# Moving the weight splits later: in the scan, and at the entry to the expert jobs

**Profile.** How to read it: one execution, slowest core, us unless ns; L and a number is a source line. 1 busy time by engine, 2 the same in 40 slices (tenths; PEclk the granted TensorE clock), 3 DMA queues, 4 the chain that set the end, 5 groups by cost and what they waited for, 6 DMA issues and landing times.

```text
span 700.8 us, 16623 instructions
## 1 busy us (share of the span) xinstructions
PE 681.5 (97%) x6940; PEld 555.7 (79%) x6940; DVE 442.5 (63%) x769; ACT 317.0 (45%) x606; POOL 305.8 (44%) x342
## 2 busy tenths in 40 slices
PE   9999999999999999999999999999999999999994
PEld 8767888788877777887888788888887888888883
DVE  4997666596765546378885555545465357767555
ACT  5653444464555543351113466556576552141232
POOL 3657555668655533111003354435543235626232
PEclk9999999999999999999999999999999999999998
DMA  8222232123342414110053486678457766414212
GB/s 276 86 65 54 67 131 65 49 84 120 109 140 79 138 50 137 46 30 0 1 205 99 167 296 230 217 268 295 146 164 257 250 208 207 121 61 121 75 75 90
DMA packets 65710, 92.47 MB, mean 132 GB/s; under 512 B 16672, under 2 KB 31776, under 8 KB 65632
## 3 DMA queue, kind: packets, MB, share of 16 engines
q1 hardware_dynamic: 59952, 72.76, 30.8%
q0 software_dynamic: 5680, 18.62, 9.0%
HBM read 67.56 MB, written 23.79 MB: 130 GB/s over the span
## 4 chain that ended last, share of the span: by engine, by line
PE 82%; DVE 9%; ACT 3%; issue 3%; POOL 2%; POOLq 0%; DVEq 0%; ACTq 0%
PE bank L776 20%; PE bank L1298 13%; PE bank L454 12%; PE bank L800 10%; PE bank L1350 7%; PE bank L668 6%; PE bank L583 4%; PE bank L558 3%; PE bank L1272 2%; PE bank L1319 2%; PE bank L705 2%; PE bank L693 1%; DVE st L599 1%; DVE sg L752 1%; DVE x L803 1%
## 5 line engine op out<-in xcount | busy, mean ns | idle before, releaser
L236 POOL TENSOR_TENSOR xl<-RAW,xh 128x1024 fp32r<-128x1024 f32 x23 | 55.5, 2411 | 120.4 <-ACT xh L235 110.6
L776 PE MATMUL bank<-XH,GH 128*128 128x512 f32 x256 | 101.8, 398 | 0.5 <-ACT sg L750 0.3
L259 ACT ACTIVATE ah<-sg 128x512 fp32r<-128x512 f32 x48 | 30.3, 632 | 158.0 <-DVE sg L752 158.0
L776 PE MATMUL bank<-XH,GL 128*128 128x512 f32 x256 | 99.9, 390 | 0.0
L776 PE MATMUL bank<-XL,GH 128*128 128x512 f32 x256 | 99.7, 389 | 0.0
L752 DVE TENSOR_TENSOR sg<-sg,bank 128x512 f32<-128x512 f32 x48 | 32.9, 685 | 76.2 <-PE bank L1298 42.4
L1164 POOL DMA_INDIRECT xg<-x1d,idxu x39 | 42.4, 1088 | 69.9 <-DVE idxu L1140 41.3
L260 DVE TENSOR_TENSOR GL<-RAW,GH 128x1024 fp32r<-128x1024 f32 (+2 forms) x47 | 53.1, 1155 | 12.3 <-ACT GH L259 10.8
L572 ACT ACTIVATE r<-r,mask 128x128 f32<-128x128 f32 x128 | 40.9, 391 | 38.1 <-DVE r L569 38.0
L569 DVE TENSOR_TENSOR r<-bank,vst 128x256 f32<-128x256 f32 x64 | 26.4, 422 | 48.7 <-PE bank L558 48.0
L776 PEld LDWEIGHTS bank<-XH,GH 128*128 128x128 f32 x256 | 48.1, 188 | 11.0 <-ACT sg L750 0.7
(11 more groups left out here) (228 smaller groups left out, 1658.2 us busy)
## 6 DMA issues: line engine op xcount, KB each, us to landing
RAW<-in_wgu SPq DMA_DIRECT2D x13, 1024.0 KB, 6.9
yd<-RAW SPq DMA_DIRECT2D x39, 256.0 KB, 4.7
RAW<-in_wsgu SPq DMA_DIRECT2D x14, 512.0 KB, 5.0
RAW<-in_wd SPq DMA_DIRECT2D x13, 512.0 KB, 5.9
x<-in_xtok SPq DMA_DIRECT2D x16, 256.0 KB, 3.2
x1d<-x SPq DMA_DIRECT2D x16, 256.0 KB, 2.5
RAW<-in_wsd SPq DMA_DIRECT2D x8, 512.0 KB, 4.1
out_x<-x SPq DMA_DIRECT2D x16, 256.0 KB, 2.0
```

The lines of the kernel that those rows point to most:

```text
L236: b = PO.op(lambda e: e.tensor_tensor(DL[:, p, :, :], draw[:, rawp(w), :, :], DH[:, p, :, :].bitcast(F32), ALU.subtract), a, dloaded[w], *f)
L776: t = PE.op(lambda e, b=b, k=k, c=c, wt=wt, xx=xx, n=n: e.matmul(bank[b][:], wt[:, p, k, c:c + 128], xx[h][:, k, :], start=(n == 1), stop= ...
```

**Timings so far.**

- profiled execution: 702.59 us
- its span: 700.8 us, 16623 instructions
- TensorE matmul busy: 681.5 us (97%)
- TensorE weight load busy: 555.7 us (79%)
- VectorE busy: 442.5 us (63%)
- ScalarE busy: 317.0 us (45%)
- GpSimd busy: 305.8 us (44%)
- share of TensorE in the chain that ended last: 82%
- mean granted TensorE clock: 0.997 of full speed

**Reference program.**

```python
x = layernorm(x + attn(x))        # x is 4 x 512 x 512, fp32
x = layernorm(x + ffn(x))
# attn: k, v projections, rotary embedding, then a scan over 32 blocks of 16 rows
def step(W, kv):
    kc, vc = kv
    z = einsum('bhsd,bhde->bhse', kc, W)
    grad = einsum('bhsd,bhse->bhde', kc, (z - vc) * inv_n)
    return (W - LR * grad, z)
# ... layernorm of z with gamma, beta, then @ Wo.T
# ffn: 8 experts, the best 2 of each row, and a shared expert
routed = einsum('te,eth->th', combine, eo)
shared = silu_and_mul(x @ w_sh_gate_up) @ w_sh_down
```

**Modification.** Two splits moved in the scan, two at the entry to the expert jobs.

In the scan, the high halves of the second shared unit's gate and up weights are made in slots 51 and 52 instead of 50 and 51, so their low halves come in slots 52 and 53. At the entry to the expert jobs, the two halves of `split_g(4)` are issued after the second and the fourth row tile of the last shared down product, instead of before the loop and after the first row tile; the load of a later expert's weights, which waits for that split, is issued after the loop.

```diff
@@ slot(n)
-            if n in (50, 51):
-                g1 = high_g1(2 * (n - 50))
-                later.append(lambda: low_g1(2 * (n - 50), g1))
+            if n in (51, 52):
+                g1 = high_g1(2 * (n - 51))
+                later.append(lambda: low_g1(2 * (n - 51), g1))
@@ program
-        split_g(4, (0,))
         for n, _ in enumerate(down_steps(3, 1)):
             if n == 0:
                 first_turns = turn_r(0, (0, 1, 2, 3))
             next(first_turns, None)
-            if n == 0:
-                split_g(4, (2,))
-                load_gate(6)
             if n == 2:
                 next(first_turns)
+            if n % 2:
+                split_g(4, (n - 1,))
+        load_gate(6)
         split_d(4)
```

**Estimate beforehand.** The prediction took TensorE to set the time, busy for 97% of the span. It summed 702.6 + 2.7 (entry) + 0.1 (scan), less a little for a partial collision, to 705.2 us, range 703.2 to 706.4.

**After the run.** Change in run time: +0.62%.

The changed kernel took 706.92 us (705.77 to 708.09), the kernel before beside it 702.48 us: 4.4 us more, a ratio of 1.0062 (95% interval 1.0043 to 1.0083). The profiled execution took 706.64 us, its span 704.8 us.

A forecast was written before the change was run, and what follows sets the result against it.

The forecast's parts named there:

- the main term: Entry to the expert jobs: the second GL meets GpSimd's running xl and ends near 393.7 us; TensorE waits about 2.2 us.
- The first expert product starts 0.5 us later: Entry to the expert jobs: RL ends at 389.95 us, so the first expert product starts at 390.1, 0.5 us later.
- TensorE waits about 2.2 us; together 2.7 us: Entry to the expert jobs: TensorE waits about 2.2 us for the second GL; with the later first product, 2.7 us lost.
- Without the collision: Entry to the expert jobs, if the second GL does not meet xl: 0.7 us lost in place of 2.7.
- a collision that might be partial: Entry to the expert jobs: GL and xl may collide only in part, so a little was taken off the sum.
- The scan loses 0.1 us: Scan: queue before 225.66 about 0.6 us shorter, 1.2 us GL added near 230; between 0.3 gained and 0.9 lost, 0.1 taken.

**Why the prediction was wrong: right mechanism, two terms too small, one not seen.**

Predicted was 705.2 us (703.2 to 706.4), most likely slower; measured 706.92 us against 702.48, outside the range. The direction, the place and the mechanism of the main term held; the sum did not: it had the scan at 0.1 us where 0.5 was lost, the wait at the entry 0.2 us too short, and TensorE's clock at nothing.

**The main cause.** At the entry to the expert jobs VectorE's second weight subtraction (GL, two operands in SBUF) now starts 0.2 us after GpSimd's subtraction for the down weights (xl), and ends 1.09 us after it: it shows as 3.27 us long in place of 1.2, and TensorE waits 2.2 us for it. With only the two splits at the entry moved the kernel took 706.65 us; when in addition xl was made to wait for GL it took 703.51 us. With only the second of the two splits moved, VectorE reached GL 0.6 us before xl, the late GL cost nothing (702.75 against 702.55 us) and xl was the long one. By the traces the collision is 2.1 of the 4.4 us; the later issue at the entry without it is 0.85, the scan 0.5, and the rest of 1.0 us goes with the half clock and with the start of the kernel, both below. The Trainium skill, "SBUF — State Buffer", section "Who interferes with whom", says the same: a VectorE instruction with two SBUF inputs contends with a GpSimd instruction that reads SBUF, and issue order decides who blocks. The traces agree, with 3.27 us one way and 2.83 us for xl (2.39 alone) the other.

**"The first expert product starts 0.5 us later".** Right: 0.48 us. VectorE has one subtraction fewer ahead of the last RL, but idles for TensorE and ScalarE early and runs the moved GL late, so the queue ends later.

**"TensorE waits about 2.2 us; together 2.7 us".** The idle time shown was 2.17 us, but the entry cost 2.9 us, 2.4 of it at this wait. The prediction counted from the start that the seventh product would have had to the end of GL. That leaves out the 0.15 us from GL's end to the product's start (394.87 to 395.02) and 0.07 us by which the next product follows more slowly behind a wait (0.30 us, else 0.23). The 2.17 us agree with the prediction by chance in part: a product is shown as 0.39 us long where the next starts after 0.23, and the idle time leaves out this tail of 0.16 us. Without the collision the prediction had 0.7 us; with xl held the trace lost 0.85, the median 1.0. I also took off a little for a collision that might be partial. The collision was whole, so that had no ground.

**"The scan loses 0.1 us".** It lost 0.5 us. The step foresaw a queue of VectorE that is 0.6 us shorter, as GpSimd's sum is not held up, and a GL of 1.2 us added where products wait. Both came: VectorE was 0.9 us earlier and TensorE gained 0.8 us, and 1.3 us were lost again. The step took the 1.1 us that TensorE already waited there as cover for the new GL; 0.7 of them lie ahead of it and are the gain, and behind it products now wait 1.1 us of their own. With the scan move alone the kernel took 703.04 us against 702.55 us; the interval of that run reaches zero, and its trace shows the 0.5 us.

**The term that was missing: TensorE's clock.** Neither the sum nor the range had it. In two traces with this wait (only the entry moved; the changed kernel repeated) the granted clock fell to half behind it, from 2.4 to 1.2 GHz for 3.4 us, and cost 1.6 us; in a third, the changed kernel's first, it did not. Before the fall TensorE had waited 1.1 us, run six products and waited 2.1 us. Of ten executions of the changed kernel six took 705.8 to 706.6 us and four 707.3 to 708.3 us. Of those four one has a trace, and it shows the half clock; of the six one has a trace, and it doesn't. The two traces start alike, so the start of the kernel does not explain their 1.6 us.

For the others only the mean granted clock of the whole execution is at hand, from which 3.4 us at half take 0.0024: it is 0.993 in three of the four, 0.995 in the fourth (707.62 us) and 0.995 to 0.997 in the six. Two of the four executions with only the entry moved have 0.993 too, and none of the 69 recorded executions of the kernel before and of the kernels with the scan move alone, with xl held, with the second split alone moved and with the wait filled is under 0.995. As an execution at 0.995 can have had such a stretch too, the exact count stays open. Time alone does not tell it either: the execution of 706.25 us, with only the entry moved, had the half clock, but was 0.85 us ahead when it came there. With the wait filled by nine matmuls whose result nobody reads, all five executions lay between 706.09 and 707.06 us; five are few where four of ten are expected, so this supports the cause more than it proves it. The Trainium skill, "TensorE: Matmul & The Clock Gate", Part 1, has the clock set by how busy TensorE has been recently, at one of two levels; the rows show just these two.

The sum as measured: 702.5 + 0.5 (scan) + 2.9 (entry) = 705.9 us for an execution at full clock, 707.5 us with the slow stretch. The first comparison's median of 706.92 us lies between the two groups; repeated, it was 706.34 us beside 702.85. Some tenths stay with the start of the kernel, ahead of everything that the change moves: the traces of all the runs put the same operation, at 47.18 us before, anywhere between 46.44 and 47.95 us. Why is open.

**What to carry to other kernels.**

Where VectorE subtracts or adds two SBUF operands and GpSimd works on SBUF too, look at which of them starts first: a move of half a microsecond decides which one is held until the other ends, and the one that TensorE waits for should start first or the other be held. Price a wait of TensorE as the start of the next product against where it would have started, not as the idle time shown, and add that a wait of some 2 us can bring the half clock behind it in part of the executions. Work that lies in a queue's idle time can still hold another engine: the long GL in the scan held GpSimd's sum, and moving it gave 0.8 us. But it costs about its full length where it lands ahead of products that wait for it, 1.3 us here.

**What the runs showed of the hardware that I had not expected.**

- Single waits of up to 1.3 us in the scan of the kernel before left the clock at 1.00, but 2.1 us of waiting, six products behind another 1.1 us, lowered it in some executions and not in others, and the lowered stretch was 3.4 us in both traces that show one.
- GpSimd is held by VectorE as well as the other way: the gather at 388.55 in the changed kernel, beside a GL that ran from 388.07 to 389.29, is shown as 1.56 us, where its neighbours take 0.95. In the kernel before it was the gather at 385.59, 1.71 us long beside a GL that ran from 385.27 to 386.49.
- Nine matmuls of 512 columns into an unread bank, shown as 2.20 us, filled a wait and added nothing to the time (706.42 us against 706.34 beside it).
